# Loading inside the first attention phase, and low-rank factors added to the dense weights, in a chain of eight layers

### What is the reference?

```python
def reference(x, ctx_4096, ...):
...
    def _L0_xattn_ref(hidden_states, key_value_states, attention_mask, position_bias, ln_weight, w_q, w_k, w_v, w_out):
        import jax, jax.numpy as jnp
        import numpy as np
        B, LQ, LK, D, H, DH = (2, 128, 128, 512, 32, 128)
        EPS = 1e-05

        def _rmsnorm(x, weight):
            var = jnp.mean(jnp.square(x), axis=-1, keepdims=True)
            return x * jax.lax.rsqrt(var + EPS) * weight
        x = _rmsnorm(hidden_states, ln_weight)
        b, lq, _ = x.shape
        lk = key_value_states.shape[1]
        h_q = (x @ w_q.T).reshape(b, lq, H, DH)
        h_k = (key_value_states @ w_k.T).reshape(b, lk, H, DH)
        h_v = (key_value_states @ w_v.T).reshape(b, lk, H, DH)
        score = jnp.einsum('bqhd,bkhd->bhqk', h_q, h_k)
        score = score + position_bias[None]
        m = attention_mask[:, None]
        score = jnp.where(m, score, -jnp.inf)
        score = jax.nn.softmax(score, axis=-1)
        score = jnp.where(m, score, 0.0)
        attn = jnp.einsum('bhqk,bkhd->bqhd', score, h_v).reshape(b, lq, H * DH)
        out = attn @ w_out.T
        return hidden_states + out

...
    def _L1_ffn_ref(x, W, bias, A, Bf, coeffs, scales):
        import jax, jax.numpy as jnp
        import numpy as np
        out = jnp.einsum('bsd,od->bso', x, W) + bias
        xa = jnp.einsum('bsd,erd->ebsr', x, A)
        w = coeffs * scales
        upd = jnp.einsum('ebsr,eor,e->bso', xa, Bf, w)
        return out + upd

...
    x = x + _L0_xattn_ref(_layernorm(x, axis=-1), ctx_4096, mask_BxSxS2_bk0, L0_xattn_position_bias, L0_xattn_ln_weight, L0_xattn_w_q, L0_xattn_w_k, L0_xattn_w_v, L0_xattn_w_out)
    x = x + _L0_ffn_ref(_layernorm(x, axis=-1), L0_ffn_gate_q, L0_ffn_gate_s, L0_ffn_up_q, L0_ffn_up_s, L0_ffn_down_q, L0_ffn_down_s)
    x = x + _L1_xattn_ref(_layernorm(x, axis=-1), ctx_4096, L1_xattn_Wq, L1_xattn_Wk, L1_xattn_Wv, L1_xattn_Wo)
    x = x + _L1_ffn_ref(_layernorm(x, axis=-1), L1_ffn_W, L1_ffn_bias, L1_ffn_A, L1_ffn_Bf, L1_ffn_coeffs, L1_ffn_scales)
    x = x + _L2_xattn_ref(_layernorm(x, axis=-1), ctx_4096, ctx_4096)
    x = x + _L2_ffn_ref(_layernorm(x, axis=-1), L2_ffn_U, L2_ffn_S, L2_ffn_V)
    x = x + _L3_xattn_ref(_layernorm(x, axis=-1), ctx_4096, ctx_4096, mask_BxSxS2_ff1, L3_xattn_wq, L3_xattn_wk, L3_xattn_wv, L3_xattn_wo)
    x = x + _L3_ffn_ref(_layernorm(x, axis=-1), L3_ffn_gate_w, L3_ffn_expert_w)
    return x
```

### What does the change do?

The load phase is gone. The first attention gets a phase of its own, which issues the loads of `x` and the context in halves from ScalarE's queue and those of weights from SyncE's. Its first group has a step string of its own, with new steps: C splits a part of the context, Y a piece of the first weights, M makes the moments of four tiles, X norms and turns a tile. In it keys and values stand among the norm's steps and queries behind them. In the other groups the four key jobs and the value jobs of the first half come first, and the string is ordered anew. Rings: four staging slots for two, four key and eight value tiles for two and two, two output banks for one, one head bank for two. The low-rank phase `lora` multiplies the two low-rank factors with each other (the second scaled ahead), adds the result to the dense weights in float32, splits the sum, and then makes one product with the tokens; A is laid out by rank rather than by input. The other low-rank phase (`svd`) loses only its branches for the dense case.

```diff
@@ -116,9 +116,11 @@
         self.hi_done = t.sem("ln_hi_done")
         self.lo_done = t.sem("ln_lo_done")
 
-    def vector(self, v):
+    def vector(self, v, after_moments=None):
         nc, G, h = self.nc, self.G, self.h
         self.vector_moments(v)
+        if after_moments is not None:
+            after_moments()
 
         def rms(tile):
 
@@ -181,7 +183,7 @@
             nc.vector.reciprocal(self.rrms[:], self.root[:]).then_inc(self.small, 1)
             v.wait_ge(self.small, B + 4)
 
-    def scalar(self, a):
+    def scalar(self, a, after_first=None):
         nc, G = self.nc, self.G
         self.scalar_roots(a)
         a.wait_ge(self.scaling, 1)
@@ -194,6 +196,8 @@
 
         for tile in range(0, self.SLOTS, self.SHARE):
             normed(tile)
+        if after_first is not None:
+            after_first()
         for tile in range(B):
             a.wait_ge(self.turned, tile + 1)
             if tile % self.SHARE == 0 and tile + self.SLOTS < B:
...
-def load_phase(nc, G, d):
-
-    with ExitStack() as ctx:
-        t = Tiles(nc, ctx, "load")
-        raw = t.sb("ctx_raw", [P, C, TOK])
-        x_in, ident_in = t.sem("x_in"), t.sem("ident_in")
-        ctx_in = [t.sem(f"ctx_in{c}") for c in range(C)]
-        hi_done, lo_done = t.sem("hi_done"), t.sem("lo_done")
-        block = ctx.enter_context(nc.Block())
-
-        @block.sync
-        def _(sp):
-            sp.dma_start(G.x[:], d["x"].rearrange("b p d -> p b d")).then_inc(x_in, 16)
-            for c in range(C):
-                sp.dma_start(raw[:, c, :], d["ctxT"][c]).then_inc(ctx_in[c], 16)
-            sp.dma_start(G.ident[:], d["ident"]).then_inc(ident_in, 16)
-            sp.wait_ge(ident_in, 16)
-
...
-        @block.scalar
-        def _(a):
-            for c in range(C):
-                a.wait_ge(ctx_in[c], 16)
-                nc.scalar.copy(G.ctx[0][:, c, :], raw[:, c, :]).then_inc(hi_done, 1)
-
...
@@ -993,7 +958,113 @@
             turn(NG - 1, True)
 
 
-def low_rank_phase(nc, G, d, name, rank, dense):
+def lora_phase(nc, G, d):
+
+    RT, OUTS = 2, 4
+    with ExitStack() as ctx:
...
+        @block.sync
+        def _(sp):
+            sp.dma_start(factors[:, 0, :], d["lora_factor0"]).then_inc(small_in, 16)
+            sp.dma_start(factors[:, 1, :], d["lora_factor1"]).then_inc(small_in, 16)
+            sp.dma_start(b_raw[:], d["lora_b"].rearrange("p (r o) -> p r o", r=RT)).then_inc(b_in, 16)
+            sp.dma_start(a_raw[:], d["lora_a"].rearrange("p (r i) -> p r i", r=RT)).then_inc(a_in, 16)
+            sp.dma_start(w_raw[:], d["lora_w"].rearrange("p (c o) -> p c o", c=C)).then_inc(w_in, 16)
+            sp.dma_start(bias[:], d["lora_bias"].partition_broadcast(P)).then_inc(bias_in, 16)
+
+        @block.gpsimd
+        def _(pool):
+            pool.wait_ge(a_in, 16)
+            for r in range(RT):
+                rounded(nc, G, a[0][:, r, :], a_raw[:, r, :]).then_inc(a_hi, 1)
+                pool.wait_ge(a_hi, r + 1)
+                nc.gpsimd.tensor_tensor(a[1][:, r, :], a_raw[:, r, :], a[0][:, r, :].bitcast(F32), ALU.subtract
+                                        ).then_inc(a_ready, 1)
+                pool.wait_ge(b_hi, r + 1)
+                nc.gpsimd.tensor_tensor(b[1][:, r, :], b_f[:, r, :], b[0][:, r, :].bitcast(F32), ALU.subtract
+                                        ).then_inc(b_ready, 1)
+            for c in range(C):
+                pool.wait_ge(w_hi, c + 1)
+                nc.gpsimd.tensor_tensor(w[1][:, c, :], w_f[:, c, :], w[0][:, c, :].bitcast(F32), ALU.subtract
+                                        ).then_inc(w_ready, 1)
+
+        @block.tensor
+        def _(pe):
+            norm.tensor(pe)
+            pe.wait_ge(norm.lo_done, C)
+            for r in range(RT):
+                pe.wait_ge(a_ready, r + 1)
+                pe.wait_ge(b_ready, r + 1)
+                for c in range(C):
+                    last = product(nc, G.ps[:, c, :], at(a, ALL, r, slice(c * P, (c + 1) * P)), at(b, ALL, r),
+                                   r == 0, r == RT - 1)
+                    if r == RT - 1:
+                        last.then_inc(folded, 1)
+            pe.wait_ge(norm.lo_done, B)
+            for tile in range(B):
+                toks = slice(tile * P, (tile + 1) * P)
+                if tile >= OUTS:
+                    pe.wait_ge(added, tile - OUTS + 1)
+                for c in range(C):
+                    if tile == 0:
+                        pe.wait_ge(w_ready, c + 1)
+                    last = product(nc, G.ps[:, OUTS + tile % OUTS, :], at(G.xn, ALL, c, toks), at(w, ALL, c),
+                                   c == 0, c == C - 1)
+                last.then_inc(projected, 1)
+
+        @block.scalar
+        def _(act):
+            def leading_b():
+                for r in range(RT):
+                    act.wait_ge(b_scaled, r + 1)
+                    nc.scalar.copy(b[0][:, r, :], b_f[:, r, :]).then_inc(b_hi, 1)
+
+            norm.scalar(act, leading_b)
+            for c in range(C):
+                act.wait_ge(w_summed, c + 1)
+                nc.scalar.copy(w[0][:, c, :], w_f[:, c, :]).then_inc(w_hi, 1)
+
+        @block.vector
+        def _(v):
+            def scaled_b():
+                v.wait_ge(small_in, 32)
+                nc.vector.tensor_tensor(weight[:], factors[:, 0, :], factors[:, 1, :], ALU.mult).then_inc(weighed, 1)
+                v.wait_ge(weighed, 1)
+                v.wait_ge(b_in, 16)
+                for r in range(RT):
+                    nc.vector.tensor_scalar(b_f[:, r, :], b_raw[:, r, :], weight[:, r:r + 1], None, ALU.mult
+                                            ).then_inc(b_scaled, 1)
+
+            norm.vector(v, scaled_b)
+            v.wait_ge(w_in, 16)
+            for c in range(C):
+                v.wait_ge(folded, c + 1)
+                nc.vector.tensor_tensor(w_f[:, c, :], w_raw[:, c, :], G.ps[:, c, :], ALU.add).then_inc(w_summed, 1)
+            v.wait_ge(bias_in, 16)
+            for tile in range(B):
+                x = G.x[:, tile, :]
+                v.wait_ge(projected, tile + 1)
+                nc.vector.tensor_tensor(x, x, G.ps[:, OUTS + tile % OUTS, :], ALU.add).then_inc(added, 1)
+                v.wait_ge(added, tile + 1)
+                nc.vector.tensor_tensor(x, x, bias[:], ALU.add).then_inc(biased, 1)
+                v.wait_ge(biased, tile + 1)
+                tile_stats(nc, G, tile)
+
...
@@ -1055,21 +1117,14 @@
                                    at(G.xn, ALL, c, slice(hf * HALF, (hf + 1) * HALF)), c == 0, c == C - 1)
                 last.then_inc(low_done, 1)
             pe.wait_ge(w_ready, len(pieces))
-            if not dense:
-                pe.wait_ge(low_out, len(halves))
+            pe.wait_ge(low_out, len(halves))
             for tile in range(B):
                 toks = slice(tile * P, (tile + 1) * P)
                 if tile >= OUTS:
                     pe.wait_ge(added, tile - OUTS + 1)
-                if dense:
-                    for c in range(C):
-                        product(nc, G.ps[:, OUTS + tile % OUTS, :], at(G.xn, ALL, c, toks), at(w, ALL, c),
-                                c == 0, False)
-                    if tile == 0:
-                        pe.wait_ge(low_out, len(halves))
                 for r in range(RT):
                     last = product(nc, G.ps[:, OUTS + tile % OUTS, :], at(low, ALL, r, toks), at(b, ALL, r),
-                                   r == 0 and not dense, r == RT - 1)
+                                   r == 0, r == RT - 1)
                 last.then_inc(projected, 1)
 
...
@@ -1467,12 +1515,6 @@
                                                    op0=ALU.mult, op1=ALU.add).then_inc(added, 1)
 
 
-L0 = Attention(
-    "l0", groups=8, dh=128, shared_kv=False, on_latents=False, scale=1.0, bias=True, mask="bool", rope=False,
-    order="aQ0 aK0 W0 aQ1 aK1 aS0 aQ2 aS1 aE0 aN0 aK2 aE1 W1 aQ3 aK3 aS2 aN1 aT0 aE2 aN2 W2 bQ0 bK0 aS3 aT1 "
-          "aE3 bQ1 bS0 aT2 aN3 aV0 W3 bK1 aT3 aV1 aA0 aV2 aA1 aV3 aO0 bQ2 aA2 bE0 bS1 bE1 bN0 aA3 bQ3 bT0 aO1 "
...
+FIRST_GROUP = (
+    "aC0 Y0 aC1 Y1 aC2 Y2 aC3 Y3 aK0 Y4 aM0 aK1 Y5 aX0 aK2 Y6 aX1 aK3 Y7 aX2 aV0 aX3 bC0 aV1 bC1 bM0 aV2 bC2 Y8 "
+    "aV3 bC3 Y9 Y10 Y11 bX0 aQ0 bX1 aQ1 W0 aS0 bX2 aQ2 aS1 aE0 bX3 aQ3 aN0 W1 aS2 aE1 bK0 aN1 aS3 aE2 bK1 W2 aT0 "
+    "aN2 aE3 bK2 W3 aT1 aN3 bK3 aT2 ")
+EVERY_GROUP = (
+    "aK0 W0 aK1 W1 aK2 W2 aK3 W3 aV0 aV1 aV2 aV3 aQ0 aQ1 aS0 aQ2 aS1 aE0 aQ3 aN0 aS2 aE1 bK0 aN1 aS3 aE2 bK1 aT0 "
+    "aN2 aE3 bK2 aT1 aN3 bK3 aT2 ")
+REST_OF_GROUP = (
+    "bV0 aT3 W4 bV1 aA0 W5 bQ0 aA1 W6 aO0 bQ1 aA2 W7 bS0 aO1 bQ2 bE0 aA3 bS1 bN0 bQ3 bE1 bS2 bN1 bE2 W8 bS3 bN2 aO2 "
+    "bT0 bE3 W9 bT1 bN3 aO3 W10 bT2 W11 bV2 bT3 bA0 bV3 W12 bA1 W13 bO0 bA2 W14 bO1 bA3 W15 bO2 bO3")
+
+
...
+def first_attention_phase(nc, G, d):
+
+
+    NJ, NG, dh = 4, 8, P
+    FIRST, REST = in_steps(FIRST_GROUP + REST_OF_GROUP), in_steps(EVERY_GROUP + REST_OF_GROUP)
+    KINDS = ("K", "V", "Q")
+    HEADS = 2 * NJ
```

(234 more changed lines are left out.)

227 lines of the change are left out of this document (added), and 2 rows, old and new, of the table order.

### What does the profiler show before the change?

How to read it: one execution, slowest core, us unless ns; L and a number is a source line. 1 busy time by engine, 2 the same in 40 slices (tenths; PEclk the granted TensorE clock), 3 DMA queues, 4 the chain that set the end, 5 groups by cost and what they waited for, 6 DMA issues and landing times. The chain is left out here.

```text
span 2637.3 us, 35116 instructions
## 1 busy us (share of the span) xinstructions
PE 2438.0 (92%) x11832; PEld 1972.2 (75%) x11832; DVE 1180.5 (45%) x2001; ACT 927.6 (35%) x2403; POOL 903.9 (34%) x687
## 2 busy tenths in 40 slices
PE   2999999999999989998999998768999999998999
PEld 1888888888888868886777776657777777776787
DVE  5223222222222344434443445667666676666422
ACT  3344444443443321114353343343333443334000
POOL 4132221322213167743232223015434444433442
PEclk9999999999999989998999999779999999999999
DMA  3021110211102033201000001011111110110111
GB/s 127 20 60 28 48 52 16 60 31 45 52 16 60 0 117 98 94 25 39 24 18 18 21 0 36 29 35 51 32 32 39 36 32 24 32 28 17 52 47 44
DMA packets 55355, 107.89 MB, mean 41 GB/s; under 512 B 7569, under 2 KB 12177, under 8 KB 55185
## 3 DMA queue, kind: packets, MB, share of 16 engines
q1 hardware_dynamic: 52288, 96.38, 12.4%
q0 software_dynamic: 3024, 11.01, 1.2%
HBM read 105.27 MB, written 2.10 MB: 41 GB/s over the span
## 5 line engine op out<-in xcount | busy, mean ns | idle before, releaser
L497 POOL TENSOR_TENSOR l_probs<-l_probs,l_recip 128x512 f32<-128x512 f32 (+1 forms) x160 | 194.0, 1213 | 764.1 <-DVE l_recip L817 450.7
L64 PE MATMUL ps<-l_wo_hi,l_heads_hi 128*128 128x512 f32 (+1 forms) x640 | 262.3, 410 | 29.5 <-DVE all_x L835 23.7
L64 PE MATMUL ps<-all_xn_hi,l_wq_hi 128*128 128x512 f32 (+1 forms) x640 | 260.9, 408 | 3.1 <-ACT l_q L658 3.1
L67 PE MATMUL ps<-all_xn_hi,l_wq_lo 128*128 128x512 f32 (+1 forms) x640 | 253.7, 396 | 0.0
L68 PE MATMUL ps<-all_xn_lo,l_wq_hi 128*128 128x512 f32 (+1 forms) x640 | 253.6, 396 | 0.0
L68 PE MATMUL ps<-l_wo_lo,l_heads_hi 128*128 128x512 f32 (+1 forms) x640 | 251.2, 393 | 0.0
L67 PE MATMUL ps<-l_wo_hi,l_heads_lo 128*128 128x512 f32 (+1 forms) x640 | 249.5, 390 | 0.0
L680 ACT ACTIVATE l_probs<-l_probs,l_neg_max 128x128 f32<-128x128 f32 x512 | 200.1, 394 | 119.9 <-DVE l_neg_max L805 65.4
L828 DVE TENSOR_TENSOR l_heads_lo<-ps,l_heads_hi 128x512 fp32r<-128x512 f32 (+1 forms) x160 | 110.0, 688 | 280.6 <-ACT l_heads_hi L694 279.2
L835 DVE TENSOR_TENSOR all_x<-all_x,ps 128x512 f32<-128x512 f32 x160 | 109.8, 686 | 268.7 <-PE ps L68 268.6
L694 ACT CAST l_heads_hi<-ps 128x512 fp32r<-128x512 f32 (+1 forms) x160 | 93.8, 586 | 299.8 <-PE ps L68 250.0
(11 more groups left out here) (307 smaller groups left out, 5676.8 us busy)
## 6 DMA issues: line engine op xcount, KB each, us to landing
l_stage<-in_l_wq SPq DMA_DIRECT2D x64, 256.0 KB, 2.6
l_stage<-in_l_wo SPq DMA_DIRECT2D x64, 256.0 KB, 2.6
glu_scales<-in_glu_scale SPq DMA_DIRECT2D x21, 512.0 KB, 4.2
glu_stage<-in_glu_w POOLq DMA_DIRECT2D x21, 512.0 KB, 5.0
l_stage<-in_l_wk SPq DMA_DIRECT2D x40, 256.0 KB, 2.6
l_stage<-in_l_wv SPq DMA_DIRECT2D x40, 256.0 KB, 2.6
moe_stage<-in_experts SPq DMA_DIRECT2D x32, 256.0 KB, 2.6
l_stage<-in_l_wq SPq DMA_DIRECT2D x16, 192.0 KB, 2.4
```

What stands on the lines that cost most here:

```text
L64: ins = nc.tensor.matmul(out, wh, xh, start=first, stop=False)
L67: nc.tensor.matmul(out, wl, xh, start=False, stop=False)
L497: nc.gpsimd.tensor_tensor(pj, pj, recip[:, n, :].unsqueeze(2).to_broadcast([P, HB, NK]), ALU.mult).then_inc(probs_ready, 1)
```

### How fast was the old version?

| what | value |
|---|---|
| time, median of 3 | 2639.66 us (2634.49 to 2646.94) |
| the profiled execution | 2638.95 us, its span 2637.3 us |
| PE busy | 2438.0 us, 92% of the span, 11832 matmuls |
| DVE, ACT, POOL busy | 1180.5 (45%), 927.6 (35%), 903.9 us (34%) |
| DMA | 107.89 MB, 41 GB/s over the span |
| first matmul | at 34.80 us |

### What did the forecast say?

TensorE was taken to set the time in all three places that the change touches. From 2639.7 us, 33 (start), 16 (low-rank stage) and 2 (order) were subtracted: 2588.7, say 2590 us, range 2575 to 2606.

### What happened to the run time?

The edit cost 2.8% of the run time.

The changed kernel takes 2716.09 us (2713.38 to 2718.11, four runs) beside 2639.26 us of the kernel before: a ratio of 1.0276, 95% interval 1.0258 to 1.0294. It is 77 us slower; 49 us less were forecast.

A forecast was written before the change was run, and what follows sets the result against it.

The forecast's parts named there:

- Their new order earns little, 2 us at most: Steady groups of the first attention: TensorE has hardly any idle time, so the new order gains 2 us at most.
- The start: Start of the first attention: key and value jobs run beside the norm, effective start at 28 us; gain 33 us.
- The low-rank stage: Low-rank stage: folding B and A into W saves 72 matmuls, 16.8 us; counted as a gain of 16 us.
- The other side: One head bank stalls each of eight groups 7 us, the start gives nothing: 2680 us; slower by over 0.5%: 0.02.

### Why was the prediction wrong?

**The main cause.** The kernel became 77 us slower because the new order of steps in the first attention stalls TensorE before its transposes. ScalarE's copy of a head's transposed probabilities stands behind the exponentials of the head two further; those wait for VectorE's pass over its scores, which waits for the first transpose itself, as only two probability tiles exist. Each transpose thus waited for the whole chain of the one before (5.66 us from start to start, with one job of 2.8 us in between, and in the second half with none). A group went from 109.46 to 123.03 us: 9.66 us of idle time and 3.91 us at a lower clock, in seven groups 95.0 us. With the old order put back alone in these seven groups the kernel took 2613.01 us, and with four probability tiles under the new order (and two staging slots for four) 2615.31 us, both 1% faster than before the change; with only the small steps of ScalarE, VectorE and GpSimd put in another order, and TensorE's own sequence as changed, it took 2645.30 us.

**"Their new order earns little, 2 us at most": this step failed.** The steady groups were taken as bound by TensorE, and since its work stayed the same the order was taken as harmless. It cost 103 us: that is how much faster the same kernel is with the old order in seven groups. That TensorE was hardly ever idle was read rightly, from slices whose digit 9 means 90% or more; by the windows it was busy for 98.5% of a group before (107.85 of 109.46 us) and for 91% after (111.76 of 123.03). But it was true of the old order; it isn't a property of the work. The order of the other engines was never walked through: one in-order chain between two transposes (0.1 us handing over, 2.3 us VectorE, 1.6 us ScalarE's exponentials, 1.0 us of two copies) against the work that TensorE has between them would have shown it. The Trainium skill, page "PSUM — Partial Sum Buffer", section "Engine vs sequencer instructions", says that the queues of ScalarE, VectorE and GpSimd are strictly first in, first out. By that rule the copy can't pass the exponentials, and the trace agrees: it started 4.4 us after its input was there, while ScalarE stood idle before the exponentials.

**The clock: not in the sum.** A first wait of 2.3 us left the granted clock at 1.00. After the second, 5.7 us later, and after the wait of 5.1 us it averaged 0.64 and 0.55 over the next 4.8 us, that is, mostly at 1.2 instead of 2.4 GHz, and was back at 1.00 afterwards. The slower matmuls make 3.91 us of the 13.57. The Trainium skill, page "TensorE: Matmul & The Clock Gate", section "What's actually happening", tells of a gate that halves the clock by how busy the engine has lately been; the trace agrees with the two levels and the order of events.

**The start: right in kind, too large.** A gain of 33 us was forecast, with the four first query jobs done near 62 us; the fourth ended near 78.5 us. By 70 us the changed kernel had issued 120 weight matmuls of 512 columns and the one before 36, which is 84 x 0.234 = 19.7 us of work ahead. The first came at 18.44 us (15 were assumed), and later TensorE waited 7.0 us for normed tiles and 5.9 us for the queries' weights, whose splits stood behind the second half's moments. The first group then has the same stalls as the others (11.4 us of waits before transposes, a clock of 0.96), and TensorE began the second group at 165.58 us, where it had been 171.57: 6.0 us are left. With four probability tiles (and two staging slots) these stalls are gone, and the second group began at 156.54 us, 15.0 us earlier than before the change. That kernel took 2615.31 us in all, so with the stalls gone too the time lies outside the forecast's 2575 to 2606 us: the term for the start was about twice too large.

**The low-rank stage: right.** 16 us were forecast from 72 fewer matmuls, and 62.23 went to 46.55 us, 15.7 us less. The wait for the weights' low parts stayed about what it was, as forecast (2.2 us before, 1.7 after).

**The other side.** The way named for a slower kernel, one head bank for two at 7 us a group, came to 2680 us: the right direction, by a reason that was wrong. Under the old order the wait for the one head bank is 0.6 us a group; and with the second head bank given back under the new order, at the price of an output bank, the kernel took 2750.41 us, 34 us more than the changed one.

### What carries over to other kernels?

A kernel whose engines all follow one order string is bound by TensorE only while each chain through the other engines is shorter than the work that TensorE has in between; after any change of the order, walk the loop that goes through a ring (here transpose, scores, exponentials, copy, next transpose) and compare it with that work. Let an engine empty a shared bank before it takes up work that depends on the same bank's producer; this reordering of the small steps gave back 71 us. Where a string can't be loosened, more slots in the ring of the right tile can be worth as much: four probability tiles for two gave back 101 us.

### What did the runs show of the hardware?

In this kernel short waits cost more than their length: 9.66 us of added idle time per group brought 3.91 us of slower matmuls with them, four tenths on top. Not each wait did: the clock stayed at 1.00 after the first of two waits of 2.3 us and averaged 0.64 after the second. With the small steps put in another order, at 5.2 us of waits a group, it averaged 0.99, and a group took 114.42 us.
